# Rope queries of two attention heads packed into one tile and scored in two passes, with part of the softmax scaling on ScalarE and the rotated sum on GpSimd

### Which function is being tuned?

```python
B, L, H = (4, 512, 512)          # as the kernel sees it
NH, HD, RD = (16, 128, 64)
QR, KVR = (192, 128)
q_latent = x @ wq_down
q_content = (q_latent @ wq_up).reshape(b, l, NH, HD)
q_rope = apply_rope((q_latent @ wq_rope).reshape(b, l, NH, RD))
kv_latent = x @ wkv_down
k_content = (kv_latent @ wk_up).reshape(b, l, NH, HD)
v = (kv_latent @ wv_up).reshape(b, l, NH, HD)
k_rope = apply_rope(x @ wk_rope)                 # one for all heads
# apply_rope(x) = x * cos + concatenate([-x2, x1]) * sin
q = concatenate([q_content, q_rope]); k = concatenate([k_content, k_rope])
scores = einsum('bqhd,bkhd->bhqk', q, k) / sqrt(HD + RD)
attn = softmax(where(causal_mask, -inf, scores))
out = einsum('bhqk,bkhd->bqhd', attn, v).reshape(b, l, NH * HD) @ wo
```

### Which lines change?

Rope weights are kept per pair of heads: one 128 column tile holds the first halves of both heads, then the second halves of both, so five passes make the raw rope query of two heads. VectorE multiplies it from PSUM by a cos table and, with the two halves of the partitions crossed, by a sin table (three instructions per pair, also for the keys, whose second projection goes away). GpSimd adds the two products, takes the low part of the cos product against the sum's high part, and adds the sin product (three instructions per pair). ScalarE copies the high part into a second tile, and four DMAs from SBUF to SBUF per pair put each head's low part into the partitions of the other head. A head's rope scores are then two passes instead of three: a tile with high and low parts stacked, against the keys' high and low part. This work runs two heads ahead: the pair's query in the even step, GpSimd and the copy in the odd step. ScalarE instead of VectorE multiplies the two wide tiles of probabilities (384 and 512 columns) by the inverse sums, which one reciprocal yields for both. In the first step of a batch the four content scores come before the four rope scores.

```diff
-SLOTS = 6
-DOWN = 5 * P
+SLOTS = 3
+PAIRS = NH // 2
+DOWN = 4 * P
...
+            for pair in range(PAIRS):
+                cols, out = slice(pair * P, (pair + 1) * P), (slice(None), pair % 2)
+                if pair >= 2:
+                    pool.wait_ge(head_stored[1], 32 * (pair - 1))
+                nc.gpsimd.tensor_copy(rope_w[out + (0,)], wqr[:, cols])
+                nc.gpsimd.tensor_copy(rope_w[out + (2,)], wqr1[:, cols]).then_inc(rope_hi, 1)
+                pool.wait_ge(rope_hi, pair + 1)
+                nc.gpsimd.tensor_tensor(rope_w[out + (1,)], wqr[:, cols], r32(rope_w[out + (0,)]),
+                                        ALU.subtract).then_inc(rope_lo, 1)
...
-                      (3 * P, wkr, 0, RD), (3 * P + RD, wkr, half, half), (3 * P + RD + half, wkr, 0, half),
-                      (4 * P, wkr, half, half), (4 * P + half, wkr, 0, half), (4 * P + RD, wkr, 0, RD)]
+                      (3 * P, wkr, 0, half), (3 * P + half, wkr, 0, half),
+                      (3 * P + RD, wkr, half, half), (3 * P + RD + half, wkr, half, half)]
...
+        def pair_ahead(b, k, j):
+            return at_head(b, k) + 2 - j % 2, 0 if j in (2, 3) else 1
...
+            def load_rope(pair):
+                sp.dma_start(r32(rope_w[:, pair % 2, :, :].rearrange("p s c -> p (s c)")),
+                             r32(d["rope_w"][pair])).then_inc(head_loaded[0], 16)
+
+            def move_pair(b, pair):
+                n = b * NH + 2 * pair
+                sp.wait_ge(rope_ready, 3 * n + 6)
+                sp.wait_ge(rope_low_ready, 2 * n + 4)
+                for part in range(2):
+                    for half in range(2):
+                        src = half * RD + part * RD // 2
+                        dst = half * RD + (1 - part) * RD // 2
+                        sp.dma_start(r32(qr[dst:dst + RD // 2, pair % 2, part, :]),
+                                     r32(qr_lo[src:src + RD // 2, :])).then_inc(rope_moved, 16)
...
-            def rope_low(b, k, par):
-                n = at_head(b, k)
-                pool.wait_ge(qr_hi_ready, n + 1)
-                nc.gpsimd.tensor_tensor(qr_lo[:, par, :], qr_full[:, :], r32(qr_hi[:, par, :]),
-                                        ALU.subtract).then_inc(qr_lo_ready, 1)
+            def rope_low(n, par):
+                hold(pool, rope_ready, 3 * n + 3, passed)
+                nc.gpsimd.tensor_tensor(qr[:, par, 0, :], qr_c[:, :], qr_s[:, :], ALU.add).then_inc(rope_ready, 1)
+                hold(pool, rope_ready, 3 * n + 4, passed)
+                nc.gpsimd.tensor_tensor(qr_c[:, :], qr_c[:, :], r32(qr[:, par, 0, :]), ALU.subtract).then_inc(
+                    rope_low_ready, 2)
+                hold(pool, rope_low_ready, 2 * n + 2, passed)
+                if not isinstance(n, int) or n > 0:
+                    hold(pool, rope_moved, 32 * n, passed)
+                nc.gpsimd.tensor_tensor(qr_lo[:, :], qr_c[:, :], qr_s[:, :], ALU.add).then_inc(rope_low_ready, 2)
...
             def step(b, k, j, first=False, last=False, tail=False, ending=False, out=False, rows_of=None, coming=None):
+                if j % 2 == 1 and not last:
+                    rope_low(*pair_ahead(b, k, j))
...
+            def rope_copy(n, par):
+                act.wait_ge(rope_ready, 3 * n + 4)
+                nc.scalar.activation(qr[:, par, 1, :], r32(qr[:, par, 0, :]), ACT.Copy).then_inc(rope_ready, 2)
...
+            def normalize(b, k, par, i):
+                act.wait_ge(rsum_ready, at_head(b, k) * TT + TT)
+                nc.scalar.activation(probs[:, par, i, 0:(i + 1) * P], probs[:, par, i, 0:(i + 1) * P], ACT.Copy,
+                                     scale=rsum[:, par, i:i + 1]).then_inc(probs_ready, 1)
...
-                if not first:
-                    probs_high(b, k - 1, 0)
-                    probs_high(b, k - 1, 1)
-                exps(b, k, cur, 0)
                 if first:
                     values_high(b)
+                    query_high(b, k + 1, new)
+                    for i in range(TT):
+                        exps(b, k, cur, i)
+                    return
+                probs_high(b, k - 1, 0)
+                probs_high(b, k - 1, 1)
+                exps(b, k, cur, 0)
+                if j % 2 == 1 and not last:
+                    rope_copy(*pair_ahead(b, k, j))
                 exps(b, k, cur, 1)
                 if rows_of is not None:
                     take_logits(rows_of, j - 1)
-                if not first:
-                    probs_high(b, k - 1, 2)
-                    probs_high(b, k - 1, 3)
+                probs_high(b, k - 1, 2)
+                probs_high(b, k - 1, 3)
                 if not last:
                     query_high(b, k + 1, new)
                 elif coming:
@@ -873,16 +930,18 @@
                     h_high(coming, 1)
                 exps(b, k, cur, 2)
                 exps(b, k, cur, 3)
-                if not first:
-                    context_high(b, k, j)
+                normalize(b, k, cur, 2)
+                normalize(b, k, cur, 3)
+                context_high(b, k, j)
...
-            def query(b, k, par, bank, slot, mm, free):
-                after(pe, free, at_head(b, k))
-                three(nc, ps[:, bank, :], head_w[:, par, slot, :], head_w[:, par, slot + 1, :], q0_hi[:, :],
-                      q0_lo[:, :], True, False)
-
-                nc.tensor.matmul(ps[:, bank, :], head_w[:, par, slot + 2, :], q1_hi2[:, :], start=False,
-                                 stop=False)
-                nc.tensor.matmul(ps[:, bank, :], head_w[:, par, slot + 2, :], q1_lo[:, :], start=False,
-                                 stop=True).then_inc(mm, 1)
-
-            def rope_query(b, k, par):
-                pe.wait_ge(head_loaded[par], at_head(b, k) * 8 + (16 - 8 * par))
-                query(b, k, par, QRP, 3, qr_mm, qr_full_ready)
+            def query(bank, w):
+                three(nc, ps[:, bank, :], w[:, 0, :], w[:, 1, :], q0_hi[:, :], q0_lo[:, :], True, False)
+
+                nc.tensor.matmul(ps[:, bank, :], w[:, 2, :], q1_hi2[:, :], start=False, stop=False)
+                return nc.tensor.matmul(ps[:, bank, :], w[:, 2, :], q1_lo[:, :], start=False, stop=True)
+
+            def rope_query(n, par):
+                pe.wait_ge(head_loaded[0], 48 if isinstance(n, int) and n == 0 else 16 * n + 16)
+                if not isinstance(n, int) or n > 0:
+                    pe.wait_ge(rope_ready, 3 * n - 3)
+                query(QRP, rope_w[:, par, :, :]).then_inc(qr_mm, 2)
 
             def content_query(b, k, par):
-                query(b, k, par, QC, 0, qc_mm, qc_lo_ready)
-
-            def score(b, k, par, i, first):
+                pe.wait_ge(head_loaded[par], at_head(b, k) * 8 + 8 if par else at_head(b, k) * 16 + 48)
+                after(pe, qc_lo_ready, at_head(b, k))
+                query(QC, head_w[:, par, :, :]).then_inc(qc_mm, 1)
+
+            def score_content(b, k, par, i, first):
                 n = at_head(b, k)
                 if i == 0:
                     after(pe, qc_lo_ready, n + 1)
-                    after(pe, qr_lo_ready, n + 1)
-
                 if first and i == 0:
                     pe.wait_ge(lat_lo, b * 4 + 3)
-                    pe.wait_ge(kr_ready, 2 * b + 2)
                 if first and i == TT - 1:
                     pe.wait_ge(lat_lo, b * 4 + 4)
                 after(pe, exp_done, n * TT if first else n * TT + (i + 1 - TT))
-                out = ps[:, S0 + i, 0:WIDTH[i]]
                 q, keys = slice(i * P, (i + 1) * P), slice(0, WIDTH[i])
-                three(nc, out, qc_hi[:, par, q], qc_lo[:, par, q], kv_hi[:, keys], kv_lo[:, keys], True, False)
-                three(nc, out, qr_hi[:, par, q], qr_lo[:, par, q], kr_hi[:, keys], kr_lo[:, keys], False,
-                      True).then_inc(scores_mm, 1)
+                three(nc, ps[:, S0 + i, 0:WIDTH[i]], qc_hi[:, par, q], qc_lo[:, par, q], kv_hi[:, keys], kv_lo[:, keys],
+                      True, False)
+
+            def score_rope(b, k, j, i, first):
+                n = at_head(b, k)
+                if i == 0:
+                    pe.wait_ge(rope_moved, 32 * (n - j % 2) + 64)
+                if first and i == 0:
+                    pe.wait_ge(kr_ready, 2 * b + 2)
+                out, q = ps[:, S0 + i, 0:WIDTH[i]], qr[:, 1 if j in (2, 3) else 0, j % 2, i * P:(i + 1) * P]
+                nc.tensor.matmul(out, q, kr_hi[:, 0:WIDTH[i]], start=False, stop=False)
+                nc.tensor.matmul(out, q, kr_lo[:, 0:WIDTH[i]], start=False, stop=True).then_inc(scores_mm, 1)
+
+            def score(b, k, j, par, i):
+                score_content(b, k, par, i, False)
+                score_rope(b, k, j, i, False)
...
-                if not last:
-                    rope_query(b, k + 1, new)
+                if j % 2 == 0 and not ending:
+                    rope_query(*pair_ahead(b, k, j))
+                if first:
+                    score_content(b, k, cur, 0, True)
```

(153 more changed lines are left out.)

130 lines of the change are left out of this document (66 added, 64 removed).

### What did one profiled run look like?

One profiled execution on the slowest core, in us unless ns is written; L12 is line 12 of the kernel. 1 busy time (PEld: TensorE's weight loads), 2 busy tenths in 40 slices (PEclk: granted clock), 3 DMA queues, 4 the chain that ended last, 5 costly groups with the idle time before them and its releaser, 6 DMA issues. The chain is left out here.

```text
span 1997.2 us, 32077 instructions
## 1 busy us (share of the span) xinstructions
PE 1849.3 (93%) x9892; PEld 1598.4 (80%) x9893; DVE 1069.0 (54%) x2524; ACT 632.1 (32%) x1475; POOL 864.0 (43%) x854
## 2 busy tenths in 40 slices
PE   5879998999899998999959999999799999999990
PEld 4368887888788887888847888888699999999990
DVE  2657786877767786877546744444422222222224
ACT  0234443544434443544321111111233233233320
POOL 1223333633344334633330156522745555566755
PEclk9989999999999999999969999999899999999996
DMA  9531120433023120423063144311544444446987
GB/s 294 191 116 33 59 105 17 125 98 140 17 88 104 67 105 17 125 76 140 1 231 134 47 152 143 134 63 19 184 166 152 140 168 168 137 155 195 216 181 181
DMA packets 113435, 243.70 MB, mean 122 GB/s; under 512 B 23081, under 2 KB 41385, under 8 KB 110142
## 3 DMA queue, kind: packets, MB, share of 16 engines
q1 hardware_dynamic: 85768, 158.35, 23.8%
q0 software_dynamic: 18880, 74.72, 12.9%
q10 hardware_dynamic: 8698, 9.51, 1.6%
HBM read 177.24 MB, written 86.93 MB: 132 GB/s over the span
## 5 line engine op out<-in xcount | busy, mean ns | idle before, releaser
L65 PE MATMUL ps_routed<-wt_hi,h_tile_hi 128*128 x632 | 211.6, 335 | 5.1 <-DVE h_tile_lo L2208 5.1
L67 PE MATMUL ps_routed<-wt_hi,h_tile_lo 128*128 x632 | 205.0, 324 | 0.0
L66 PE MATMUL ps_routed<-wt_lo,h_tile_hi 128*128 x632 | 204.3, 323 | 0.0
L682 POOL TENSOR_TENSOR qr_lo<-qr_full,qr_hi 128x512 fp32r<-128x512 f32 x64 | 83.4, 1303 | 254.5 <-DVE qr_hi L1207 254.5
L798 ACT ACTIVATE pt_hi<-ps_attn 128x128 fp32r<-128x128 f32 (+3 forms) x256 | 108.9, 439 | 248.6 <-PE ps_attn L977 247.1
L804 ACT ACTIVATE probs<-ps_attn,nmx 128x128 f32<-128x128 f32 (+3 forms) x256 | 134.2, 528 | 105.9 <-DVE nmx L1223 105.9
L688 POOL TENSOR_TENSOR xt<-xt,gated 128x512 f32<-128x512 f32 x64 | 82.2, 1289 | 193.8 <-DVE gated L1362 193.8
L2215 DVE SCALAR_TENSOR_TENSOR act<-ps_routed,slot_weight,silu 128x352 f32<-128x352 f32 x79 | 46.1, 584 | 216.7 <-PE ps_routed L67 216.7
L2079 POOL TENSOR_TENSOR wt_lo<-raw,wt_hi 128x704 fp32r<-128x704 f32 (+1 forms) x105 | 156.6, 1524 | 0.0
L65 PE MATMUL ps_shared<-h_hi,gu_hi 128*128 128x512 f32 x352 | 138.8, 394 | 13.3 <-POOL gu_lo L1589 13.3
L1196 DVE TENSOR_TENSOR pt_lo<-ps_attn,pt_hi 128x128 fp32r<-128x128 f32 (+3 forms) x256 | 123.6, 487 | 43.8 <-ACT pt_hi L798 41.7
(11 more groups left out here) (302 smaller groups left out, 5170.5 us busy)
## 6 DMA issues: line engine op xcount, KB each, us to landing
raw<-in_w_exp POOLq DMA_DIRECT2D x14, 2176.0 KB, 9.2
head_w_in<-scratch_head_w SPq DMA_DIRECT2D x64, 384.0 KB, 3.1
scratch_xs<-in_blank SPq DMA_DIRECT2D x16, 1320.0 KB, 6.6
rows_in<-scratch_xs SPq DMA_DIRECT2D x80, 256.0 KB, 2.8
scratch_xs<-y SPq DMA_DIRECT2D x79, 256.0 KB, 2.0
wmod<-in_wmod ACTq DMA_DIRECT2D x6, 1024.0 KB, 8.1
scratch_head_w<-head_w SPq DMA_DIRECT2D x16, 384.0 KB, 2.8
raw<-in_w_sgu SPq DMA_DIRECT2D x5, 1024.0 KB, 5.3
```

The costliest lines, as they stand in the source:

```text
L65: nc.tensor.matmul(out, w_hi, x_hi, start=start, stop=False)
L66: nc.tensor.matmul(out, w_hi, x_lo, start=False, stop=False)
L67: return nc.tensor.matmul(out, w_lo, x_hi, start=False, stop=stop)
L682: nc.gpsimd.tensor_tensor(qr_lo[:, par, :], qr_full[:, :], r32(qr_hi[:, par, :]), ALU.subtract).then_inc(qr_lo_ready, 1)
```

### How long did it take before?

| what | value |
|---|---|
| median of 3 runs | 1996.36 us (1994.16 to 1998.2) |
| the profiled execution | 1999.02 us, span 1997.2 us |
| TensorE busy over the span | 1849.3 us (93%) |
| VectorE, ScalarE, GpSimd busy | 1069.0, 632.1, 864.0 us |
| stage, read from the windows | setup to about 110 us, attention to about 1010 us, experts to the end |
| TensorE busy in 200 to 1000 us | 776.9 of 800 us |
| head weights, DRAM to SBUF, issue to landing | median 3.1 us (64 loads of 384 KB) |
| softmax scaling by VectorE (all four widths) | 256 instructions, mean 506 ns |
| GpSimd's longest idle row: for the rope query's high part from VectorE | 254.5 us |

### Did it help?

Run time went up by 4.5%.

The changed kernel takes 2086.07 us (median, 2085.73 to 2086.72) against 1997.28 us of the kernel before on the same chip: ratio 1.0446 [1.0428, 1.0464], 4.5% slower.

A forecast was written before the change was run, and what follows sets the result against it. The prediction took attention to be bound by TensorE (busy 25.85 of 26 us), with VectorE close behind; 1996 us less 89 us of TensorE work plus 36 us of new waiting gave 1943 us, range 1918 to 1970.

The forecast's parts named there:

- 89 us come off the busy engine: TensorE in attention: 78 us less over 64 heads (rope query, rope score pass) plus 11 us for one projection per batch.
- the 0.64 us of a rope score pass: TensorE, per head: one of three rope score passes goes, 0.12 + 0.12 + 0.17 + 0.23 = 0.64 us.
- the 4.9 us that the forecast took off it: TensorE, group of four heads: each head loses 0.58 us of rope query and 0.64 us of rope scores.
- VectorE does not bind by its sum, but by order: VectorE in attention: about 7.2 us of work per head, under the new step of about 8 us; order binds instead.
- the half-partition multiplies: VectorE: three multiplies per pair, about 1.03 us per head if half the partitions cost as much as all.
- the new rope chain: Odd steps: multiplies 2.05 us, three GpSimd adds at 1.30 us, DMAs 2 to 3 us; about as long as the step.
- 1 to 2 us were allowed: Batch starts: 1 to 2 us of new TensorE waiting at each, part of the 36 us.
- 36 us of new waiting: TensorE: 1 us of new waiting in 32 odd steps and 1 to 2 us at each batch start, together 36 us.
- ScalarE stuck on the copy and the low parts landing late: Rival, attention steps: every step delayed by over 1.4 us, eating all 89 us; about 2005 us; slower given 0.05.

### Why was the prediction wrong?

It forecast 1943 us and a faster kernel; the kernel takes 2086.07 us, 4.5% more than before.

**The main cause, shown.** The change put VectorE's rotation of the pair's rope query and ScalarE's two wide scalings ahead of the context's low part, on which TensorE's transposes and output projection wait. TensorE's waits for that value rose from 3.0 to 88.8 us, and behind 23 of the 24 long ones (2.84 to 3.25 us) its clock was down. With the context's high part taken ahead of the scalings, one line of ScalarE's order, the kernel took 2000.81 us; with the rotation after the low part alone 2036.93 us; with both 1993.79 us. No work was added or removed in these three, so 92 us of slowdown are order. That is more than the whole difference of 89 us.

**"89 us come off the busy engine."** Right in kind, not confirmed in size. 458 recorded TensorE instructions left the attention, and a step that nothing holds up fell from 9.2 to 8.6 us, as the 0.64 us of a rope score pass said. With both orders mended TensorE's busy time in the attention fell by 61.4 us; that number counts overlapping, modelled durations and is not the same quantity as distances between starts. In those distances the second group of four heads of the first batch went from 48.5 us before to 47.7 us with both orders mended, so of the 4.9 us that the forecast took off it 0.8 showed.

**"VectorE does not bind by its sum, but by order."** The sum was right in direction, as VectorE's busy time in the attention fell from 655.7 to 608.5 us, and the half-partition multiplies did cost as much as full ones (1.41 us for two of 64 partitions, 0.68 us for one of 128). "By order" was the right question, and here the prediction failed: it followed only the new rope chain (multiplies, GpSimd, transfers) and ScalarE's copy, and never asked what stands behind the new instructions in their own queues. That is the step that failed. The context's low part stands there, and at the start of each batch the values' low part, for which TensorE waited 2.9 to 3.0 us each time where 1 to 2 us were allowed. It was to be read off the diff: the rotation is ahead of `invert_wide` and `context_low`, and the scalings that need `invert_wide` are ahead of `context_high`.

**"36 us of new waiting."** This allowance of 1 us in 32 steps and a little at each batch start was the mis-sized term. TensorE's idle time in the attention rose by 104.5 us (40.7 to 145.2). The chain for which the 36 us were mainly meant did not hold it up: no wait for the low parts' transfers is among TensorE's in the changed kernel, and only 4.7 us, in nine places, once the order was mended, though a step that met this wait then took 9.3 us where it took 8.6 with the rotation left in place.

**The clock was not in the sum.** Before the change TensorE was granted 0.98 of its full 2.4 GHz over the attention, after it 0.92. Behind one gap of 3.16 us the granted clock of a 7 us stretch was 0.60, and 512 column matmuls started 0.42 us apart instead of 0.23. That is the lower level of 1.2 GHz for most of the stretch. The step with this gap took 13.6 us; the same step with an equal gap but a granted clock of 1.00 behind it, the one exception of 24, took 11.2 us. With nearly the same matmuls, the busy time was 849.8 us as changed and 805.8 us with both orders mended, so by estimate about 44 us of the loss came from the clock. The attention's two windows differ by 87 us (995 against 908), which these terms split: 104.5 us more idle, 44 us of low clock, less 61.4 us of work removed. The Trainium skill's page "TensorE: Matmul & The Clock Gate", section "HAM oscillation — how this bites in real kernels", describes a kernel in which the wait between two bursts of matmuls sends the engine back to half rate and the cost is paid again at every burst. This case's trace agrees behind 23 of its 24 long gaps and not behind the one whose clock stayed at 1.00.

**"ScalarE stuck on the copy and the low parts landing late" as the strongest way to the other side.** It foresaw slower steps, but named the wrong instructions. With the copy moved behind the exponentials, in the mended order, the kernel took 1992.88 us instead of 1993.79 us: nothing that can be told from noise. In the order of the change itself the copy was not moved.

**Where the expected gain went.** Even in the mended order the kernel is only 0.2% faster than before. Of TensorE's 61.4 us saved, 54.5 us came back as idle time, nearly all of it in five waits: 21.4 us before transposes and 5.0 us more before the context, both for the low part of the probabilities, 12.0 us for the values' low part at the start of the batches, 10.8 us for head weights, and 4.7 us for the transfers. The first is VectorE's: the step behind a rotation has 2.1 us of extra work at its start. So is the third: in the first step of a batch the rotation is ahead of the values' low part in every one of these kernels. With the two sine multiplies cut to 8 columns the step behind a rotation fell from 9.88 to 8.6 us, the waits before transposes to 10.9 us, that for the values' low part to 6.5 us, and the kernel to 1974.13 us, 20 us less, for 1.05 us of VectorE time per pair. The saved rope query of these steps (1.15 us of matmuls) does not show even then: they take as long as the steps that make a rope query. What holds them there was not tested. The head weights' load is issued by SyncE, in order, behind its new waits for each pair's low part; in one of the four places where TensorE waited for it (2.63 us), its two transfers stood among two of 1320 KB and landed 8.0 us after issue, where the median is 2.7 us. That the load is late for these reasons was read from the trace and not tested.

**The scalings' place is at fault, not their engine.** Back on VectorE, with the rotation left in place, they gave 2065.93 us, 20 us less than as changed, but 65 us more than with the scalings on ScalarE behind the context's high part. Which engine is better for them once the rotation is last was not tested.

### What carries over to other kernels?

When work is moved to another engine or batched for two heads, list for each engine what used to run right behind the place where the new instructions go, and find who waits for that; an engine's busy sum says nothing of it. Put operations that release the bottleneck engine first in each queue, and those that feed a later step last: here two swaps of lines were worth 92 us. A wait of some 3 us on TensorE can cost more than itself: here the clock was down behind 23 of 24 such waits, and one step lost 2.4 us more by it than its twin with the same wait. Look also at the special steps, such as the first of a batch: the same order stood there a second time, and both swaps passed it by.

### What did the runs show of the hardware?

- A multiply over 64 of 128 partitions costs VectorE as much as one over all (two took 1.41 us, one full one 0.68 us), so a rotation in two crossed halves pays for two full passes.
- VectorE's scaling from SBUF to SBUF slows when GpSimd works at the same time. With the scalings back on VectorE the 384 column one took 0.42 us in the 25 cases in which GpSimd stood idle, and up to 1.43 us, which was also the median, in the 39 that began beside a GpSimd instruction; in the kernel before it took 0.41 to 0.42 us in 39 and up to 1.33 us in 25. An addition or subtraction with one source in PSUM showed no such stretching: the context's low part took 0.66 to 0.69 us in the same run, beside GpSimd or not. The Trainium skill's "GPSIMD Engine Reference", section "1. Specifications", says that GpSimd's SBUF interfaces are shared with VectorE, and that VectorE instructions contend which run in a two port mode or have two inputs in SBUF. The durations agree with a shared interface; which of the two conditions the scaling meets no run here shows.
- TensorE's granted clock behind a gap, over the 7 us from its end: as changed, 24 gaps of 2.84 to 3.25 us were followed by 0.58 to 0.80 in 23 cases and by 1.00 in one. With the scalings back on VectorE, 24 gaps of 2.49 to 2.91 us were followed by 0.54 to 0.76 in 19 cases and by 1.00 in five. With the context's high part taken first, the eight gaps of 1.28 us all left it at 1.00, but one of 1.37 us was followed by 0.76. So the length of a single gap does not settle it.
